# Gram matrix of a linear attention built transposed, in three operand slots, with fp32 attention per chunk

### Which function is being tuned?

```python
B, T, D = x.shape            # 2, 2048, 512; 16 heads of 32
xn = _layernorm(x, norm_scale, norm_bias)
q, k, v = xn @ Wq + bq, xn @ Wk + bk, xn @ Wv + bv
k = where(mask, -inf, k); v = where(mask, 0.0, v)
q = softmax(q, axis=-1)      # per head
k = softmax(k, axis=2)       # over the 2048 rows
attn = einsum('bhse,bhsd->bhed', k, v)
y = einsum('bhtd,bhed->bhte', q, attn)
scale, shift = split(silu(emb) @ film_emb_W + film_emb_b, 2)   # emb: 2 x 1024
h = _layernorm(y, film_norm_scale, film_norm_bias) * (1 + scale) + shift
return x + silu(h) @ film_out_W + film_out_b
```

### What does the change do?

The Gram matrix is now built with z as the stationary operand and exp(k) as the moving one, so it comes out transposed and the transposes after it go. Its operands have three slots instead of two. ACT writes exp(k) to one of two PSUM banks and also makes its high part; DVE makes the low part and adds up exp(k), both from PSUM; the subtraction of the maximum from k is done by POOL from tile 2 on, where POOL added up exp(k) before. The last two tiles are taken bank by bank, and each finished bank is copied out and multiplied by Wv in plain fp32 while the others go on; the division by the sums comes after that product. The loops of the stage are unrolled. The core of the diff, in the order POOL, ACT, DVE, PE:

```diff
+        RING = 3
+        ek_h = sb("ek_high", [P, RING, D], F32R)
+        ek_l = sb("ek_low", [P, RING, D], F32R)
+        z_h = sb("z_high", [P, RING, D], F32R)
+        z_l = sb("z_low", [P, RING, D], F32R)
...
-                def sum_ek(i, u):
-                    pool.wait_ge(ek_ready, n0 + i + 1)
-                    need(pool, acc_s, n0 + i)
-                    g.tensor_tensor(colbuf[:, :], colbuf[:, :], k32[:, i, :], ALU.add).then_inc(acc_s, 1)
-
-                z_low(0, 0)
-                z_low(1, 1)
-                pool.wait_ge(mt2, b + 1)
-                pool.wait_ge(ek_ready, n0 + 2)
-                g.tensor_tensor(colbuf[:, :], k32[:, 0, :], k32[:, 1, :], ALU.add).then_inc(acc_s, 2)
-                with pool.Fori(1, TILES // 2) as pair:
-                    for u in range(2):
-                        z_low(pair * 2 + u, u)
-                        sum_ek(pair * 2 + u, u)
+                def k_shift(i):
+                    if i == 2:
+                        pool.wait_ge(msb_s, b + 1)
+                    g.tensor_tensor(k32[:, i, :], k32[:, i, :], M_sb[:, :], ALU.subtract).then_inc(ks_ready, 1)
+
+                z_low(0)
+                z_low(1)
+                z_low(2)
+                k_shift(2)
+                k_shift(3)
+                for i in range(3, TILES):
+                    z_low(i)
+                    if i + 1 < TILES:
+                        k_shift(i + 1)
...
+                def exp_k(i):
                     act.wait_ge(ks_ready, n0 + i + 1)
-                    a.activation(k32[:, i, :], k32[:, i, :], ACT.Exp).then_inc(ek_ready, 1)
-
-                def z_high(i, u):
-                    need(act, g_done, n0 + i - 1)
-                    a.activation(z_h[:, u, :], z32[:, i, :], ACT.Copy).then_inc(zh_ready, 1)
+                    if i >= 2:
+                        act.wait_ge(acc_s, n0 + i - 1)
+                    a.activation(PS[:, 4 + i % 2, :], k32[:, i, :], ACT.Exp).then_inc(ek_ready, 1)
+
+                def ek_high(i):
+                    need(act, g_done, n0 + i - RING + 1)
+                    if b and i == 0:
+                        act.wait_ge(o_done, n0)
+                    act.wait_ge(ek_ready, n0 + i + 1)
+                    a.activation(ek_h[:, i % RING, :], PS[:, 4 + i % 2, :], ACT.Copy).then_inc(ekh_s, 1)
+
+                def z_high(i):
+                    need(act, g_done, n0 + i - RING + 1)
+                    a.activation(z_h[:, i % RING, :], z32[:, i, :], ACT.Copy).then_inc(zh_ready, 1)
...
                 def film_high(c, u):
                     act.wait_ge(wf_in[u], 16 * (c - u) + 32)
-                    need(act, film_mm, c)
-                    if isinstance(c, int) and c == 0:
+                    if c:
+                        act.wait_ge(film_mm, c)
+                    else:
                         act.wait_ge(q_done, TILES)
...
+                z_high(0)
+                z_high(1)
+                z_high(2)
+                exp_k(0)
+                ek_high(0)
+                act.wait_ge(ks_ready, n0 + 2)
+                a.activation(M_sb[:, :], PS[:, 5, :], ACT.Copy).then_inc(msb_s, 1)
+                act.wait_ge(msb_s, b + 1)
+                exp_k(1)
+                ek_high(1)
                 eT_keep(TILES - 3, 1)
-                z_high(2, 0)
-                exp_k(3, 1)
-                z_high(3, 1)
+                exp_k(2)
+                ek_high(2)
                 exp_q(TILES - 2, 0)
-                exp_k(4, 0)
-                z_high(4, 0)
-                exp_k(5, 1)
-                z_high(5, 1)
-                eT_keep(TILES - 2, 0)
-                exp_q(TILES - 1, 1)
-                exp_k(6, 0)
-                z_high(6, 0)
-                eT_keep(TILES - 1, 1)
-                if b == 0:
-                    film_high(0, 0)
-                exp_k(7, 1)
-                z_high(7, 1)
-                if b == 0:
-                    film_high(1, 1)
-                    with act.Fori(1, EC // 2) as pair:
-                        for u in range(2):
-                            exp_k(pair * 2 + (u + FILM_AT), u)
-                            z_high(pair * 2 + (u + FILM_AT), u)
-                            film_high(pair * 2 + u, u)
-                with act.Fori((FILM_AT + EC) // 2 if b == 0 else 4, TILES // 2) as pair:
-                    for u in range(2):
-                        exp_k(pair * 2 + u, u)
-                        z_high(pair * 2 + u, u)
+                for i in range(3, TILES):
+                    exp_k(i)
+                    z_high(i)
+                    ek_high(i)
+                    if i == 4:
+                        eT_keep(TILES - 2, 0)
+                        exp_q(TILES - 1, 1)
+                    if i == 5:
+                        eT_keep(TILES - 1, 1)
+                    if b == 0 and FILM_AT <= i + 1 < FILM_AT + EC:
+                        film_high(i + 1 - FILM_AT, (i + 1 - FILM_AT) % 2)
+
+                def gt_keep(c):
+
+                    if c < C - 1:
+                        act.wait_ge(g_blk, (C - 1) * b + c + 1)
+                    else:
+                        act.wait_ge(g_done, n0 + TILES)
+                    if c == 0:
+                        act.wait_ge(zl_ready, n0 + TILES)
+                    a.activation(gT[:, c, :], PS[:, c, :], ACT.Copy).then_inc(gt_ready, 1)
...
+                def ek_low(i):
                     dve.wait_ge(ekh_s, n0 + i + 1)
-                    v.tensor_tensor(ek_l[:, u, :], k32[:, i, :], ek_h[:, u, :].bitcast(F32),
+                    need(dve, g_done, n0 + i - RING + 1)
+                    if b and i == 0:
+                        dve.wait_ge(o_done, n0)
+                    v.tensor_tensor(ek_l[:, i % RING, :], PS[:, 4 + i % 2, :], ek_h[:, i % RING, :].bitcast(F32),
                                     ALU.subtract).then_inc(ekl_ready, 1)
 
-                def film_low(c, u):
+                def sum_ek(i):
+                    if i == 0:
+                        v.tensor_copy(colbuf[:, :], PS[:, 4, :]).then_inc(acc_s, 1)
+                    else:
+                        dve.wait_ge(acc_s, n0 + i)
+                        v.tensor_tensor(colbuf[:, :], PS[:, 4 + i % 2, :], colbuf[:, :], ALU.add).then_inc(acc_s, 1)
...
+                for i in range(4, TILES):
+                    if i == 4:
+                        q_softmax(TILES - 2, 0)
+                    if i == 6:
+                        q_softmax(TILES - 1, 1)
+                    ek_low(i)
+                    sum_ek(i)
+                    if b == 0 and FILM_AT <= i < FILM_AT + EC:
+                        film_low(i - FILM_AT)
...
+                    v.tensor_tensor(R32[:, js, :], PS[:, 7, half * D // 2:(half + 1) * D // 2]
+                                    .rearrange("p (c t) -> p c t", t=P), rdm[:, js, :], ALU.mult).then_inc(rs_ready, 1)
+                    dve.wait_ge(rs_ready, 2 * b + half + 1)
+                    v.tensor_tensor(R32[:, js, :], R32[:, js, :], cvm[:, js, :], ALU.add).then_inc(r_ready, 1)
...
+                def gram_block(i, c, first=False, final=False):
+                    r, cols = i % RING, slice(c * P, (c + 1) * P)
+                    return three(PS[:, c, :], z_h[:, r, cols], z_l[:, r, cols], ek_h[:, r, :], ek_l[:, r, :],
+                                 first, final)
...
+                def attn_part(c):
+
+                    pe.wait_ge(gt_ready, C * b + c + 1)
+                    if c == 0:
+                        if b == 0:
+                            pe.wait_ge(film_row, 2)
+                        pe.wait_ge(wv_scaled, C)
+                    for j in range(C):
+                        cols = slice(j * P, (j + 1) * P)
+                        last = nc.tensor.matmul(PS[:, 7, cols], Wv[:, c, cols], gT[:, c, cols], start=c == 0 and j == 0,
+                                                stop=c == C - 1, skip_group_check=True)
+                    if c == C - 1:
+                        last.then_inc(r_done, 1)
+
+                for i in range(TILES - 2):
+                    if i == 4:
+                        transpose_e(TILES - 2, 0)
+                    if i == 6:
+                        transpose_e(TILES - 1, 1)
+                    gram(i)
+                    if b == 0 and FILM_AT <= i < FILM_AT + EC:
+                        film_rows(i - FILM_AT)
+
+                i, j = TILES - 2, TILES - 1
+                pe.wait_ge(ekl_ready, n0 + i + 1)
+                pe.wait_ge(zl_ready, n0 + i + 1)
+                gram_block(i, 0)
+                gram_block(i, 1)
+                pe.wait_ge(ekl_ready, n0 + j + 1)
+                pe.wait_ge(zl_ready, n0 + j + 1)
+                gram_block(j, 0, False, True).then_inc(g_blk, 1)
+                gram_block(i, 2)
+                sum_rows()
+                gram_block(j, 1, False, True).then_inc(g_blk, 1)
+                gram_block(i, 3).then_inc(g_done, 1)
+                attn_part(0)
+                gram_block(j, 2, False, True).then_inc(g_blk, 1)
```

(200 more changed lines are left out.)

108 lines of the change are left out of this document (30 added, 78 removed).

### Where does the old version spend its time?

How to read it: one execution, slowest core, us unless ns; L and a number is a source line. 1 busy time by engine, 2 the same in 40 slices (tenths; PEclk the granted TensorE clock), 3 DMA queues, 4 the chain that set the end, 5 groups by cost and what they waited for, 6 DMA issues and landing times.

```text
span 525.9 us, 8105 instructions
## 1 busy us (share of the span) xinstructions
PE 482.1 (92%) x2416; PEld 387.5 (74%) x2416; DVE 383.1 (73%) x628; ACT 223.5 (43%) x427; POOL 300.2 (57%) x332
## 2 busy tenths in 40 slices
PE   4987999999688789999999999999996899999997
PEld 3766788877455458788888878888774677888885
DVE  5789888878969993555575688888799795555554
ACT  5875333333243353455452433333342343355543
POOL 2467844444746560587784244444445895187783
PEclk9999999999887989999999999999998999999999
DMA  8610111102012311034342111110100000023343
GB/s 254 227 42 21 40 40 40 40 1 80 1 41 80 100 61 40 18 125 139 124 134 85 60 51 48 42 40 20 41 0 1 0 1 0 1 100 129 133 131 109
DMA packets 19394, 34.72 MB, mean 66 GB/s; under 512 B 2572, under 2 KB 2600, under 8 KB 19368
## 3 DMA queue, kind: packets, MB, share of 16 engines
q1 hardware_dynamic: 19352, 34.38, 20.2%
q10 hardware_dynamic: 16, 0.00, 0.0%
HBM read 25.99 MB, written 8.39 MB: 65 GB/s over the span
## 4 chain that ended last, share of the span: by engine, by line
PE 64%; DVE 19%; issue 7%; POOL 4%; ACT 3%; DVEq 1%; DMA 1%; SPq 0%; ACTq 0%; POOLq 0%
PE PS L1030 17%; PE PS L1032 17%; PE PS L1031 16%; PE PS L1036 7%; PE PS L1253 4%; DVE ek_high L864 3%; DVE ek_low L866 3%; DVE k L859 2%; DVE zT_low L873 1%; PE PS L1280 1%; DVE eq L896 1%; ACT z L658 1%; DVE q_max L725 1%; DVE k L706 1%; POOL rstd L342 1%
## 5 line engine op out<-in xcount | busy, mean ns | idle before, releaser
L658 ACT ACTIVATE z<-PS,filmB,filmA 128x128 f32<-128x128 f32 x128 | 48.2, 458 | 63.5 <-PE PS L1036 63.2
L387 POOL TENSOR_TENSOR z_low<-z,z_high 128x512 fp32r<-128x512 f32 x32 | 50.0, 1566 | 41.3 <-ACT z_high L559 41.3
L1030 PE MATMUL PS<-z_high,ek_high 128*128 128x512 f32 x128 | 56.3, 440 | 16.7 <-DVE ek_low L866 14.1
L352 POOL TENSOR_TENSOR exp_q<-exp_q,rq 128x512 f32<-128x512 f32 x28 | 29.5, 1052 | 69.5 <-DVE rq L733 69.5
L983 DVE TENSOR_TENSOR z<-PS,z 128x512 f32<-128x512 f32 x32 | 22.1, 691 | 44.0 <-PE PS L1032 44.0
L1030 PE MATMUL PS<-Wk_high,zT_high 128*128 128x512 f32 x128 | 53.9, 421 | 0.1
L1030 PE MATMUL PS<-Wo_high,ek_high 128*128 128x512 f32 x128 | 53.0, 414 | 1.0 <-POOL ek_low L413 0.8
L1032 PE MATMUL PS<-z_high,ek_low 128*128 128x512 f32 x128 | 53.4, 417 | 0.0
L1031 PE MATMUL PS<-z_low,ek_high 128*128 128x512 f32 x128 | 53.4, 417 | 0.0
L1030 PE MATMUL PS<-Wq_high,zT_high 128*128 128x512 f32 x128 | 52.7, 412 | 0.0
L413 POOL TENSOR_TENSOR ek_low<-z,ek_high 128x512 fp32r<-128x512 f32 x30 | 38.7, 1291 | 23.7 <-ACT ek_high L664 23.7
(11 more groups left out here) (142 smaller groups left out, 1160.8 us busy)
## 6 DMA issues: line engine op xcount, KB each, us to landing
xs<-in_x SPq DMA_DIRECT2D x62, 256.0 KB, 2.7
out<-z SPq DMA_DIRECT2D x32, 256.0 KB, 2.0
z<-in_L_cond_film_emb_W SPq DMA_DIRECT2D x8, 256.0 KB, 2.8
k<-in_L_cond_film_emb_W SPq DMA_DIRECT2D x8, 256.0 KB, 3.1
k<-in_L_cond_Wk SPq DMA_DIRECT2D x4, 256.0 KB, 4.9
k<-in_L_cond_Wq SPq DMA_DIRECT2D x4, 256.0 KB, 7.0
eq<-in_L_cond_Wv SPq DMA_DIRECT2D x1, 1024.0 KB, 7.2
eq<-in_L_cond_film_out_W SPq DMA_DIRECT2D x1, 1024.0 KB, 7.5
```

Of the source, the lines that this page charges most:

```text
L352: g.tensor_tensor(heads(es[:, :]), heads(es[:, :]), per_head(rq[:, u, :]), ALU.mult).then_inc(en_ready, 1)
L387: g.tensor_tensor(z_l[:, u, :], z32[:, i, :], z_h[:, u, :].bitcast(F32), ALU.subtract).then_inc(zl_ready, 1)
L658: a.activation(s32[:, u, c * P:(c + 1) * P], PS[:, 6, c * P:(c + 1) * P], ACT.Silu, bias=filmB[:, c, b:b + 1], scale=filmA[:, c, b:b + 1]) ...
L1030: nc.tensor.matmul(out_ps, lh, rh, start=start, stop=False)
```

### What were the times without the change?

| what | value |
|---|---|
| time, median of 3 runs | 527.13 us (524.49 to 527.89) |
| profiled execution: its own time, its span | 527.95 us, 525.9 us |
| busy share PE, DVE, ACT, POOL | 92%, 73%, 43%, 57% |
| mean granted PE clock, whole span | 0.981 of full |
| 100 to 135 us: PE busy, granted clock | 32.97 of 35 us, 1.00 |
| 135 to 150 us (Gram, batch 0): PE busy, granted clock | 10.97 of 15 us, 0.77 |
| 165 to 180 us (Gram with FiLM): PE busy, granted clock | 11.05 of 15 us, 0.89 |
| 200 to 210 us: PE busy, granted clock | 9.49 of 10 us, 1.00 |
| first and last low-part matmul of the Gram matrix | 124.1 and 442.6 us |

### What did the forecast say?

In the Gram stage PE waits for its operands, and the new order closes two loops of waits. The sum is 527 + 12 + 17 + 6 - 11 = 551; predicted 550 us, 8 times in 10 between 531 and 572.

### What happened to the run time?

Change in run time: +6.1%.

The changed kernel takes 558.2 us (median of 4 runs, 557.32 to 559.51), the kernel before 526.73 us in the same comparison (4 runs, 524.49 to 527.89). The ratio is 1.0607, with a 95% interval of 1.0578 to 1.0636: the change makes the kernel 6.1% slower, by 31.5 us. The profiled execution has a span of 556.6 us.

What follows compares the result with a forecast made beforehand.

Steps and rivals of the forecast that it cites:

- the two rings: Gram stage: the new order closes two loops of waits, costing 12 us in batch 1, 17 in batch 0.
- the clock's cost: Gram stage: PE idles more, and its clock, already below full there, may cost another 6 us.
- the second ring: Batch 1: POOL's shift stands between two z_low, so a tile takes about 4.1 us for 3.1, losing about 12 us.
- the gain at the stage's end: After the Gram stage: transposes and splits removed, about 3 of 8.6 us left, 5.5 us less per batch, 11 in all.
- The round at full clock: Batch 0, Gram tile with FiLM: about 8 us instead of 5.6, seven such tiles costing 17 us.
- The other side: Gram stage: loops overlap more, stage near PE's own time, kernel about 492 us; faster by over 1% given 0.15.

### Why was the prediction right?

The forecast was 550 us (531 to 572), slower; 558.2 us was measured. The direction and the two rings were right. Of the sizes, the clock's cost was put too low, the second ring's cost and the gain at the stage's end too high, and a gain was left out.

**The main cause.** ACT runs its program in order. The change put the split of FiLM chunk c ahead of exp(k) of tile c+6, and that split waits until the one operand buffer is free, that is for FiLM matmuls that stand behind Gram tile c+5. So exp(k), the copy of z and z_low of tile c+6 could not be made while tile c+5 was multiplied. A round grew from 5.6 to 10.26 us, and the Gram stage of batch 0 from 91.5 to 118.3 us, 26.8 of the 30.7 us between the two spans. With the split moved back behind the tile's own operands, and nothing else, the changed kernel took 518.95 us instead of 558.2; with it moved ahead in the kernel before, and nothing else, that one took 557.62 us instead of 528.29.

**The round at full clock was sized right.** The forecast summed Gram tile, FiLM matmuls, splits, exp(k), copy and z_low to about 8 us. With matmuls of zero weights put into PE's idle time, which kept the clock full, the round took 7.70 us and the changed kernel 547.74 us.

**The clock's cost was mis-sized.** The forecast took it as 6 us. PE idles from the FiLM matmuls' end at 174.74 us (174.50 + 0.24) to the next Gram tile at 178.50, 3.8 us that come back in every round; from 170 to 190 us the granted clock is 0.67, and the matmuls of a Gram tile take 0.43 us for 0.23, which is 1.2 GHz for 2.4. With the idle time filled, the granted clock was 1.00 and the Gram stage of batch 0 was 14.5 us shorter. The Trainium skill says in "TensorE: Matmul & The Clock Gate", section "What's actually happening", that "the default state is throttled, and activity releases the throttle". The trace agrees: the slow matmuls come back behind each idle time, and are gone where it is filled. The clock's term is the largest error of the forecast.

**The second ring was right in kind and oversized.** The forecast put POOL's shift of k (the subtraction of the maximum) in lockstep with its z_low, through exp(k) and the copy of z, at 4.1 us a tile and 12 us in batch 1. It is 3.79 us a round, nine rounds long: the handovers take about 0.09 us a round, for which the forecast had 0.3. The kernel before took 28.9 us for the same nine tiles (410.56 to 439.46), the changed one 34.1 (437.16 to 471.25), so the ring cost 5.2 us. With the shift one tile earlier, and nothing else, the changed kernel took 546.73 us instead of 558.2, a larger gain than the ring's cost, since the rounds then go at PE's pace and no longer at POOL's.

**The stage's end gained less than forecast.** Of the 8.6 us between the last Gram matmul and the first use of the attention matrix about 3 were to be left, a gain of 5.5 us in each batch. In batch 1 2.9 us are left (478.73 to 481.65). But PE has to do some of the removed time's work earlier: half of the product with Wv stands between the last Gram matmuls (twice 0.89 us), and six matmuls of the last tile but one now wait behind the last tile's operands (about 1.4 us). From PE's start on the last tile's operands to the first use of the attention matrix it took 12.5 us before (439.46 to 452.00) and 10.4 after (471.25 to 481.65), so 2.1 us were gained and not 5.5.

**A gain was left out.** From the end of the transposes ahead of the stage to PE's start on tile 6, batch 1 took 28.2 us before (382.36 to 410.56) and 26.0 after (411.17 to 437.16), 2.2 us that the forecast didn't count. In the kernel before DVE has about half of the chain of waits there, and its subtraction for the low part of exp(k), mostly 1.64 us long, takes 0.69 us when it reads PSUM; that this is the gain was not shown by a run of its own. Against it, the copy of the column maxima is 0.8 us longer.

**The sum.** Batch 1 adds up as 0.8 - 2.2 + 5.2 - 2.1 = 1.7 us, where 6.5 had been forecast (12 less 5.5). Batch 0 lost 26.8 us where 17.5 had been forecast (17 + 6 - 5.5), for the most part the clock's 8.5. The 4.8 us too much in one batch offset half of the 9.3 us too little in the other, so the total came nearer than its terms, and that part is luck.

**The other side.** The strongest case against the forecast, 492 us if the rings overlapped, has a real kernel close by: with both orders mended the changed kernel takes 501.65 us, 4.2% faster than the kernel before. The expected gain was there and was lost to two orders of work.

What stays open: 2.2 us more lie outside the Gram stages (0.8 ahead of the first, 0.4 between them, 1.0 behind the second) and were not followed up. The 14.5 us for the clock rest on one profiled execution of one kernel.

### What carries over to other kernels?

When work with a single buffer is woven into a pipeline, put it on the in-order engine behind the next tile's own operands and not ahead of them: a wait in an in-order program holds everything after it, and the period becomes the sum of the ring and no longer its longest member (here 10.26 us a tile for 4.3). The same holds for one engine doing two steps of the same tile with another engine's steps between them; give one of the two a tile of lead. Read the sign of it in the profile: every engine's busy share falls, and the chain of waits passes through each engine once a round.

### What did the runs show of the hardware?

**DVE and POOL hold each other up, and a PSUM operand avoids it.** The same subtraction for the low part of exp(k), in the Gram stage of batch 0, before with two operands in SBUF (first fence, groups by line on DVE) and after with one in PSUM (second fence):

```profile
L866 DVE TENSOR_TENSOR ek_low<-k,ek_high 128x512 fp32r<-128x512 f32 x16 | 17.8, 1110 | 0.6
```

```profile
L853 DVE TENSOR_TENSOR ek_low<-PS,ek_high 128x512 fp32r<-128x512 f32 x16 | 11.0, 690 | 59.1 <-ACT ek_high L563 59.0
```

Before it took 0.69 us while POOL was idle (at 125.17 us) and 1.66 while POOL ran z_low (at 131.97). After it took 0.68 to 0.69 us always, also beside z_low (at 132.40), and z_low had a median of 1.28 us for 1.55. The Trainium skill, in "GPSIMD Engine Reference", section "1. Specifications", says that GpSimd shares its SBUF interfaces with VectorE, with contention when a VectorE instruction has two SBUF inputs or runs in a 2-port mode; the trace agrees. It also shows the price of a third z_low that POOL now does ahead of the stage, until 121.7 us. DVE's copy of the maxima, from SBUF to SBUF, before, when POOL was idle, and after, beside that z_low:

```profile
L853 DVE TENSOR_SCALAR colbuf<-k_max_col x2: 426/426/426, 119.9 to 381.2; 128x512 f32<-128x512 f32 x2
```

```profile
L840 DVE TENSOR_SCALAR colbuf<-k_max_col x2: 1191/1192/1193, 120.8 to 409.2; 128x512 f32<-128x512 f32 x2
```

It is 0.77 us longer in each batch, and PE waits for it.

**The clock falls and rises within one round.** In the changed kernel the Gram tile runs at 0.43 us a matmul, the FiLM matmuls behind it are back at 0.23 us (0.24 us at 174.50), and after 3.8 us of idle time the next tile is at 0.43 again. So a mean of 0.67 stands for full and half clock in turn, not for a level between.
